# New orders for all four engines and all banks in a vision tower kernel, and a signal of its own for GpSimd's remainders

## The diff under test

The four lists are made anew: the same steps, each once, in other orders, and other banks for the products. The first lines of each list are shown here. Among the moves: on TensorE `tok:2` stands ahead of `tr0:0`, `tr0:1` ahead of `k:0.0`, `gm` ahead of `den:0`, and `S:2` stands after group 2 of keys and queries instead of right behind `S:1`; on VectorE `wl:0` and `wl:1` stand ahead of `hF:0` and `hF:1`, and `st0:0` after both; on GpSimd `xl:2` stands ahead of `rs0:0`, and four `maskadd` steps ahead of `pb:0`; on ScalarE `spread` comes first, and `xa0:1` ahead of `ch:0`. In both versions VectorE makes the remainders of pixel tiles 0 and 1 and GpSimd those of tiles 2 to 8. GpSimd's now count up a semaphore of their own, `x_lo_pool_ready`, and the readers (TensorE, and the queue that reloads the pixel buffer) wait on the counter of the engine that made the tile.

```diff
--- before.py
+++ after.py
@@ -60,56 +60,56 @@
 
 
 PE_ORDER = """
-spread:@0 tok:0@1 tok:1@2 tr0:0@3 tok:2@4 k:0.0@5 k:0.1@6 q:0.0@7 q:0.1@0 tr0:1@1 v:0@2 tok:3@3 den:0@5 S:0@6720 v:1@1
-tr0:2@4 gm:@3 bc:0@5670 av:0@2 k:1.0@1 k:1.1@3 q:1.0@4 q:1.1@0 tr0:3@5 v:2@6 S:1@7214 S:2@6035 v:3@2 den:1@7 av:1@1
-tok:4@4 bc:1@0635 av:2@7 wo:0@2 wo:1@4 tr0:4@0 tok:5@3 tr1:0@5 k:2.0@6 k:2.1@1 ffn:0@7 tr1:1@2 q:2.0@4 tok:6@0 ffn:1@3
-q:2.1@5 tr0:5@6 zt:0@2 v:4@1 lo:0 S:3@4025 tok:7@1 k:3.0@7 den:2@6 k:3.1@0 av:3@4 bc:2@2516 tok:8@7 tr2:0@0 q:3.0@1
-q:3.1@2 wo:2@5 S:4@6047 ga:0@1 zt:1@5 v:5@2 sc:0@1 den:3@0 lo:1 av:4@6 pt:0@5 bc:3@4710 vv:0@3 wo:3@6 S:5@5014 pv:0@7
-tr2:1@2 v:6@3 tr1:2@6 tr0:6@0 ga:1@5 ffn:2@2 sc:1@6 av:5@1 S:6@4753 tr1:3@0 wo:4@6 ffn:3@1 pt:1@0 tr3:0@4 zt:2@7
-tr0:7@6 vv:1@0 lo:2 av:6@3 k:4.0@5 k:4.1@4 tr1:4@7 pv:1@6 q:4.0@0 q:4.1@2 ffn:4@3 tr2:2@5 zt:3@7 tr0:8@6 v:7@4 lo:3
-ga:2@7 vv:2@5 sc:2@1 v:8@4 zt:4@7 rk:0@5 lo:4 pt:2@1 den:4@0 tr2:3@7 k:5.0@4 out:0@2 bc:4@6351 k:5.1@0 pv:2@2 q:5.0@7
...
+spread:@0 tok:0@1 tok:1@2 tok:2@3 tr0:0@4 tr0:1@5 k:0.0@6 k:0.1@7 tok:3@0 q:0.0@1 q:0.1@2 v:0@4 v:1@5 gm:@6 den:0@3
+tr0:2@7 S:0@0124 tr0:3@5 k:1.0@3 k:1.1@7 q:1.0@6 q:1.1@0 av:0@1 bc:0@2435 tok:4@7 v:2@6 v:3@0 den:1@7 S:1@6234 tok:5@5
+tr0:4@0 bc:1@7126 av:1@3 k:2.0@4 k:2.1@5 q:2.0@0 q:2.1@1 wo:0@2 S:2@6734 tok:6@5 tok:7@2 tr0:5@0 S:3@1673 tr1:0@4
+den:2@5 av:2@2 k:3.0@0 k:3.1@4 v:4@1 wo:1@6 bc:2@5237 av:3@0 q:3.0@4 q:3.1@2 tr0:6@3 wo:2@5 v:5@7 ffn:0@0 S:4@6452
+tok:8@1 tr1:1@4 tr1:2@6 den:3@2 zt:0@5 av:4@4 tr0:7@6 lo:0 bc:3@3752 v:6@4 k:4.0@6 k:4.1@0 S:5@1235 wo:3@7 q:4.0@4
+tr2:0@6 q:4.1@0 tr0:8@1 v:7@2 av:5@3 ffn:1@5 v:8@4 den:4@0 k:5.0@3 k:5.1@1 ga:0@6 vv:0@7 wo:4@2 zt:1@0 bc:4@3671
+tr1:3@4 lo:1 ffn:2@0 S:6@2136 sc:0@7 q:5.0@5 q:5.1@4 tr1:4@1 v:9@2 av:6@3 S:7@6514 den:5@7 v:10@3 ffn:3@2 zt:2@5
+tr2:1@6 pt:0@7 lo:2 ga:1@5 pv:0@6 vv:1@7 av:7@1 bc:5@4056 zt:3@7 wo:5@1 lo:3 tr2:2@7 sc:1@3 S:8@1045 tr3:0@6 ga:2@2
...
 """
 ACT_ORDER = """
-first:0 spread: first:1 first:2 xh:1 wh:0 wh:1 xh:2 wh:2 xa0:0 ch:0 xa0:1 xh:3 ka:0.0 ka:0.1 qa:0.0 qa:0.1 ch:1 sp:0.0
-sp:0.1 lora2: xa0:2 ch:2 gcp: rb:0 xa0:3 ka:1.0 wvhalf: qa:1.0 qa:1.1 ka:1.1 sp:1.0 sp:1.1 ch:3 xh:4 rb:1 xh:5 xa0:4
-ch:4 xa1:0 xh:6 c1:0 xa1:1 ka:2.0 ka:2.1 c1:1 le:0 qa:2.0 xa0:5 gt:0 xh:7 qa:2.1 zc:0 sp:2.0 sp:2.1 ch:5 le:1 gt:1
-xh:8 xa0:6 ka:3.0 ka:3.1 rb:2 xa2:0 c2:0 qa:3.0 qa:3.1 sp:3.0 sp:3.1 ea:0 zc:1 xa0:7 ex:0 pc:0 rb:3 ev:0 xa2:1 xa1:2
-c2:1 c1:2 ch:6 xa0:8 ea:1 le:2 xa1:3 gt:2 ex:1 c1:3 xa3:0 pc:1 c3:0 zc:2 ch:7 le:3 ev:1 gt:3 xa1:4 ka:4.0 ka:4.1 c1:4
-xa2:2 qa:4.0 qa:4.1 zc:3 ch:8 c2:2 le:4 ea:2 gt:4 ev:2 ex:2 zc:4 sp:4.0 xa2:3 kr:0 pc:2 sp:4.1 ka:5.0 c2:3 rb:4 ka:5.1
-xa2:4 qa:5.0 qa:5.1 c2:4 xa3:1 ea:3 ea:4 c3:1 sp:5.0 ex:3 ex:4 sp:5.1 pc:3 pc:4 ev:3 rb:5 xa1:5 ev:4 c1:5 xa1:6 xa3:2
-le:5 c1:6 c3:2 xa3:3 gt:5 c3:3 le:6 xa1:7 zc:5 gt:6 kr:1 zc:6 xa1:8 c1:7 xa3:4 kr:2 xa2:5 c3:4 le:7 c1:8 c2:5 gt:7
...
+spread: first:0 first:1 first:2 xh:1 wh:0 wh:1 xh:2 wh:2 xh:3 xa0:0 xa0:1 ch:0 ch:1 ka:0.0 lora2: ka:0.1 qa:0.0 qa:0.1
+sp:0.0 sp:0.1 xa0:2 wvhalf: xa0:3 ch:2 gcp: ch:3 xh:4 ka:1.0 ka:1.1 qa:1.0 qa:1.1 sp:1.0 xh:5 sp:1.1 rb:0 xh:6 xa0:4
+ch:4 rb:1 xh:7 ka:2.0 ka:2.1 qa:2.0 qa:2.1 sp:2.0 sp:2.1 xa0:5 xh:8 xa1:0 ch:5 c1:0 ka:3.0 ka:3.1 rb:2 xa0:6 qa:3.0
+qa:3.1 sp:3.0 ch:6 sp:3.1 xa1:1 le:0 xa1:2 gt:0 c1:1 c1:2 xa0:7 zc:0 ch:7 rb:3 ka:4.0 ka:4.1 xa2:0 xa0:8 qa:4.0 qa:4.1
+ch:8 sp:4.0 sp:4.1 c2:0 le:1 ka:5.0 ka:5.1 gt:1 ea:0 ev:0 xa1:3 zc:1 rb:4 c1:3 le:2 xa1:4 qa:5.0 qa:5.1 c1:4 sp:5.0
+sp:5.1 gt:2 xa2:1 ex:0 zc:2 c2:1 pc:0 le:3 ea:1 gt:3 ev:1 xa2:2 zc:3 rb:5 xa3:0 c2:2 c3:0 ex:1 ea:2 xa1:5 ev:2 xa2:3
+pc:1 c1:5 c2:3 ex:2 ea:3 ev:3 pc:2 xa3:1 xa1:6 c3:1 c1:6 le:4 ex:3 gt:4 pc:3 le:5 zc:4 gt:5 le:6 xa3:2 gt:6 zc:5 c3:2
+xa1:7 kr:0 c1:7 xa2:4 zc:6 kr:1 xa3:3 c2:4 xa1:8 c3:3 le:7 xa2:5 c1:8 gt:7 ea:4 xa2:6 ev:4 zc:7 c2:5 c2:6 le:8 ea:5
...
 """
 DVE_ORDER = """
-zeros: first:0 first:1 first:2 xl:1 bias: hF:0 st0:0 wl:0 mv0:0 wl:1 hF:1 st0:1 mv0:1 wl:2 cl:0 kf:0.0 cm:0.0 kf:0.1
-qf:0.0 cm:0.1 vp:0 qf:0.1 cl:1 hF:2 st0:2 mv0:2 hF:3 fl:0 st0:3 mk:0.0 mv0:3 mk:0.1 vp:1 cl:2 an:0 kf:1.0 cm:1.0
-qf:1.0 vp:2 qf:1.1 kf:1.1 cm:1.1 cl:3 mk:1.0 mk:1.1 mk:2.0 mk:2.1 fl:1 vp:3 hF:4 st0:4 mv0:4 an:1 an:2 h1:0 st1:0 h1:1
-mv1:0 st1:1 mv1:1 cl:4 hF:5 st0:5 mv0:5 kf:2.0 lg:0 cm:2.0 kf:2.1 gr:0 cm:2.1 z:0 lg:1 qf:2.0 hF:6 qf:2.1 vp:4 h2:0
-st0:6 st2:0 mv0:6 mv2:0 gr:1 cl:5 z:1 mk:3.0 mk:3.1 hF:7 fl:2 kf:3.0 kf:3.1 cm:3.0 cm:3.1 an:3 hF:8 st0:7 qf:3.0 mv0:7
-h1:2 qf:3.1 st1:2 mk:4.0 mk:4.1 sm:0 fl:3 h2:1 an:4 st2:1 pr:0 mv2:1 vp:5 mv1:2 st0:8 h1:3 mv0:8 st1:3 mk:5.0 mk:5.1
-h3:0 vp:6 mv1:3 st3:0 lg:2 cl:6 sm:1 gr:2 mv3:0 an:5 z:2 mk:6.0 h1:4 mk:6.1 st1:4 pr:1 lg:3 mv1:4 cl:7 gr:3 h2:2 xk:0
-st2:2 z:3 mv2:2 an:6 xr:0 kf:4.0 h3:1 cm:4.0 kf:4.1 lg:4 cm:4.1 h2:3 vp:7 st2:3 gr:4 mv2:3 st3:1 z:4 sm:2 qf:4.0 vp:8
...
+zeros: first:0 first:1 first:2 xl:1 bias: wl:0 wl:1 hF:0 hF:1 st0:0 wl:2 mv0:0 st0:1 mv0:1 cl:0 cl:1 kf:0.0 cm:0.0
+hF:2 kf:0.1 st0:2 cm:0.1 mv0:2 hF:3 st0:3 qf:0.0 mv0:3 qf:0.1 vp:0 vp:1 fl:0 cl:2 mk:0.0 mk:0.1 kf:1.0 cl:3 kf:1.1
+cm:1.0 qf:1.0 cm:1.1 qf:1.1 hF:4 st0:4 vp:2 mv0:4 vp:3 fl:1 an:0 mk:1.0 mk:1.1 hF:5 cl:4 st0:5 mv0:5 an:1 kf:2.0
+cm:2.0 kf:2.1 h1:0 qf:2.0 st1:0 qf:2.1 mv1:0 mk:2.0 mk:2.1 cm:2.1 hF:6 hF:7 st0:6 cl:5 mk:3.0 fl:2 an:2 mk:3.1 kf:3.0
+kf:3.1 mv0:6 cm:3.0 cm:3.1 an:3 h1:1 st0:7 st1:1 qf:3.0 mv1:1 mv0:7 h1:2 qf:3.1 st1:2 vp:4 mv1:2 lg:0 mk:4.0 gr:0
+mk:4.1 z:0 cl:6 vp:5 fl:3 an:4 cl:7 h2:0 hF:8 st2:0 st0:8 mv2:0 mv0:8 vp:6 kf:4.0 cm:4.0 kf:4.1 mk:5.0 mk:5.1 qf:4.0
+qf:4.1 cm:4.1 an:5 cl:8 lg:1 h1:3 vp:7 st1:3 fl:4 gr:1 kf:5.0 mv1:3 cm:5.0 z:1 kf:5.1 vp:8 cm:5.1 h1:4 st1:4 h2:1
+mv1:4 st2:1 lg:2 mv2:1 mk:6.0 gr:2 mk:6.1 qf:5.0 qf:5.1 sm:0 an:6 vp:9 mk:7.0 z:2 fl:5 pr:0 mk:7.1 lg:3 h2:2 st2:2
...
 """
 POOL_ORDER = """
-ident: heads: mask: maskadd:0 maskadd:1 pb:0 pb:1 maskadd:2 rs0:0 xl:2 rs0:1 hb:0 maskadd:3 xl:3 pb:2 qk:0.0 qk:0.1
-pb:3 rs0:2 hb:1 pb:4 hb:2 rs0:3 pb:5 pb:6 pb:7 pb:8 hb:3 maskadd:4 qk:1.0 maskadd:5 qk:1.1 xl:4 maskadd:6 maskadd:7
-rs0:4 xl:5 rs1:0 hb:4 rs1:1 xl:6 rs0:5 hc:0 hc:1 hb:5 maskadd:8 xl:7 qk:2.0 rs0:6 qk:2.1 xl:8 hb:6 rs2:0 qk:3.0 rs0:7
-qk:3.1 hb:7 rs2:1 rs1:2 rs0:8 hc:2 hb:8 rs1:3 rs3:0 hc:3 xd:0 rs1:4 hc:4 rs2:2 rs2:3 qk:4.0 qk:4.1 rs3:1 rs2:4 o:0
-xd:1 qk:5.0 qk:5.1 rs1:5 hc:5 rs1:6 rs3:2 rs3:3 hc:6 xd:2 rs1:7 xd:3 hc:7 rs1:8 rs3:4 hc:8 rs2:5 rs2:6 xd:4 o:1 o:2
-rs2:7 rs2:8 rs3:5 rs3:6 xd:5 xd:6 rs3:7 rs3:8 xd:7 o:3 xd:8 o:4 o:5 o:6 o:7
+ident: heads: mask: maskadd:0 maskadd:1 maskadd:2 maskadd:3 pb:0 pb:1 maskadd:4 xl:2 rs0:0 rs0:1 xl:3 hb:0 hb:1 pb:2
+pb:3 pb:4 pb:5 rs0:2 qk:0.0 qk:0.1 rs0:3 pb:6 hb:2 hb:3 pb:7 pb:8 xl:4 maskadd:5 qk:1.0 qk:1.1 xl:5 rs0:4 maskadd:6
+hb:4 xl:6 rs0:5 xl:7 maskadd:7 qk:2.0 rs1:0 hb:5 qk:2.1 hc:0 xl:8 maskadd:8 rs0:6 hb:6 qk:3.0 rs1:1 qk:3.1 rs1:2 hc:1
+rs0:7 hc:2 hb:7 rs2:0 rs0:8 hb:8 qk:4.0 qk:4.1 rs1:3 hc:3 rs1:4 rs2:1 hc:4 qk:5.0 qk:5.1 rs2:2 rs3:0 rs1:5 rs2:3 xd:0
+hc:5 rs3:1 rs1:6 hc:6 xd:1 rs3:2 rs1:7 xd:2 hc:7 rs2:4 rs3:3 rs1:8 rs2:5 o:0 hc:8 rs2:6 xd:3 o:1 rs2:7 rs2:8 rs3:4
+rs3:5 xd:4 rs3:6 rs3:7 xd:5 xd:6 o:2 o:3 rs3:8 xd:7 o:4 xd:8 o:5 o:6 o:7
 """
 
 
@@ -245,7 +245,7 @@
             "headmask_ready", "mask01_ready", "maskadd_ready", "zeros_ready", "bias_ready", "parity_ready",
             "pick_ready", "pick_turned", "spread_ready", "lora_doubled", "g_mm", "g_ready", "wv_halved",
 
-            "pos_ready", "x_hi_ready", "x_lo_ready", "tok_mm", "hF_ready", "xn0_lo_ready", "k_mm", "k_min", "k_exp",
+            "pos_ready", "x_hi_ready", "x_lo_ready", "x_lo_pool_ready", "tok_mm", "hF_ready", "xn0_lo_ready", "k_mm", "k_min", "k_exp",
             "kT_ready", "q_mm", "q_min", "q_exp", "qT_ready", "v_mm", "vpad_ready", "qs_ready", "kcum_ready",
             "qk_ready", "den_mm", "den_floor", "rden_ready", "rdenb_mm", "rdenb_ready", "s_mm", "s_masked", "av_mm",
             "attnT_ready", "wo_mm", "hbo_ready", "h1_ready",
@@ -266,6 +266,14 @@
 
             return PIECES + i
 
+        on_dve = [i for i in range(1, NT) if f"xl:{i}" in DVE_ORDER.split()]
+
+        def x_split(i):
+
+            if i == 0 or i in on_dve:
+                return s["x_lo_ready"], PIECES + sum(j <= i for j in on_dve)
+            return s["x_lo_pool_ready"], sum(j not in on_dve for j in range(1, i + 1))
+
...
         block = ctx.enter_context(nc.Block())
 
         @block.sync
@@ -276,7 +284,7 @@
 
             def load_next_x(i):
 
-                sp.wait_ge(s["x_lo_ready"], split_count(i - NX))
+                sp.wait_ge(*x_split(i - NX))
                 load_x(i)
 
             def load_w(n, dst, signal):
@@ -402,7 +410,7 @@
             def x_lo_step(i):
                 pool.wait_ge(s["x_hi_ready"], split_count(i))
                 nc.gpsimd.tensor_tensor(x_lo[:, i % 2, :, :], xT[:, i % NX, :, :], x_hi[:, i % 2, :, :].bitcast(F32),
-                                        ALU.subtract).then_inc(s["x_lo_ready"], 1)
```

(23 more changed lines are left out.)

14 lines of the change are left out of this document (8 added, 6 removed).

## The program it belongs to

```python
h = patches @ W_proj.T + b_proj + pos_emb
h = h + linear_attention(ln(h))      # elu(x)+1 features of q and k, 16 heads of 16, causal sums over 36 tokens
h = h + ffn(ln(h))                   # base + router softmax over 8 (bf16) times rank 8 LoRA
h = h + causal_softmax_attention(ln(h))   # one head of 256, Q, K, V without bias
h = h + channel_mix(ln(h))           # token shift with mu_r, mu_k; sigmoid(r) * (relu(k)**2 @ W_v)
```

## The kernel as it stood

| | before |
|---|---|
| time, median of 3 | 184.25 us |
| profiled execution | 184.31 us |
| its span | 182.6 us |
| TensorE (PE) busy | 165.3 us, 91% |
| VectorE (DVE) busy | 118.9 us, 65% |
| ScalarE (ACT) busy | 104.1 us, 57% |
| GpSimd (POOL) busy | 105.7 us, 58% |
| mean granted TensorE clock | 0.972 |

### Profiler output for the unedited kernel

How to read it: one execution, slowest core, us unless ns; L and a number is a source line. 1 busy time by engine, 2 the same in 40 slices (tenths; PEclk the granted TensorE clock), 3 DMA queues, 4 the chain that set the end, 5 groups by cost and what they waited for, 6 DMA issues and landing times.

```text
span 182.6 us, 4546 instructions
## 1 busy us (share of the span) xinstructions
PE 165.3 (91%) x1612; PEld 144.1 (79%) x1612; DVE 118.9 (65%) x375; ACT 104.1 (57%) x298; POOL 105.7 (58%) x239
## 2 busy tenths in 40 slices
PE   1647899949999989999999999999999999999992
...
PEclk9996789996999999999999999999999999999999
...
## 3 DMA queue, kind: packets, MB, share of 16 engines
...
q10 hardware_dynamic: 10, 0.18, 0.3%
...
## 4 chain that ended last, share of the span: by engine, by line
PE 80%; ACT 5%; POOL 3%; DMA 3%; SPq 3%; DVE 3%; issue 2%; ACTq 0%
PE bank L488 37%; PE bank L483 22%; PE bank L558 6%; PE bank L599 5%; PE bank L524 4%; DMA xT<-in_x_dram 3%; PE bank L639 2%; POOL x_lo L404 2%; PE bank L585 2%; ACT qs L807 2%; SPq L299 2%; PE bank L671 1%; PE bank L573 1%; SPq L301 1%; ACT qk L793 1%
## 5 line engine op out<-in xcount | busy, mean ns | idle before, releaser
L765 ACT ACTIVATE ln_xn<-h,ln_nb,ln_rs 128x256 f32<-128x256 f32 x36 | 21.6, 601 | 12.9 <-POOL ln_nb L417 12.6
L411 POOL TENSOR_SCALAR ln_ve<-ln_mv 128x1 f32<-128x1 f32 x36 | 8.6, 239 | 29.7 <-DVE ln_mv L955 27.5
L1013 DVE TENSOR_TENSOR S<-bank,mask 108x432 f32<-108x432 f32 (+1 forms) x44 | 23.0, 583 | 2.1 <-PE bank L558 2.0
L414 POOL TENSOR_TENSOR ln_rs<-ln_ve,mhalf 128x1 f32<-128x1 f32 x36 | 20.5, 569 | 3.0
L483 PE MATMUL bank<-wp_hi,x_hi 128*128 128x256 f32 x48 | 15.1, 314 | 3.2 <-DVE x_lo L937 2.2
L949 DVE BATCH_NORM_STATS2 ln_st<-h 128x6 f32<-128x256 f32 x36 | 14.9, 418 | 0.4
L524 PE MATMUL bank<-ident,ln_xn 128*128 128x128 f32 x72 | 13.6, 277 | 1.2 <-ACT ln_xn L765 1.1
L558 PE MATMUL bank<-qs,kx 32*108 32x216 f32 (+1 forms) x176 | 11.8, 392 | 3.2 <-ACT qs L807 3.2
L483 PE MATMUL bank<-wp_lo,x_hi 128*128 128x256 f32 x48 | 14.6, 304 | 0.0
L483 PE MATMUL bank<-wp_hi,x_lo 128*128 128x256 f32 x48 | 14.6, 304 | 0.0
L483 PEld LDWEIGHTS bank<-wp_hi,x_hi 128*128 128x128 f32 x48 | 9.9, 206 | 4.4 <-DVE x_lo L937 2.4
...
## 6 DMA issues: line engine op xcount, KB each, us to landing
...
```

The costliest lines, as they stand in the source:

```text
L411: nc.gpsimd.tensor_scalar(L.ve[:, i:i + 1], L.mv[:, i, 1:2], LN_EPS, None, ALU.add).then_inc(L.pre_done, 1)
L414: nc.gpsimd.tensor_tensor(L.rs[:, i:i + 1], L.ve[:, i:i + 1], mhalf[:, :], ALU.pow).then_inc(L.rstd_done, 1)
L765: nc.scalar.activation(L.xn[:, i % 2, :], h[:, i, :], ACT.Identity, bias=L.nb[:, i:i + 1], scale=L.rs[:, i:i + 1]).then_inc(L.xn_done, 1)
L1013: nc.vector.tensor_tensor(S[0:t, u % 2, j, :, 0:t], bank[BANK[f"S:{u}"][j]][0:t, 0:4 * t].rearrange("p (h t) -> p h t", h=4), mask01[0:t, ...
```

## Measured

The kernel now needs 2.5% less time.

The kernel after takes 179.46 us (median of 4, 179.32 to 179.51) against 184.24 us (median of 4, 183.63 to 185.72) for the kernel before: a ratio of 0.9751, 95% interval 0.9711 to 0.9791. The profiled execution took 179.51 us with a span of 177.7 us, 4.9 us less than before. The forecast was 180.2 us. In every ratio here, runs over 1.5% above the fastest run of the same kernel are left out.

The account below looks back on a forecast made before the run. TensorE was taken as the bound, 165.3 us busy in 182.6 us. Of 4.1 us idle plus 1.8 us clock, 5.9 us, about two thirds would go: 184.25 - 4.0 = 180.2 us, 8 times in 10 between 176.3 and 186.0 us.

Parts of the forecast that it names:

- The limit and the kind of gain: Whole kernel: TensorE bounds it, 165.3 us busy in 182.6 us; only its idle time and low-clock time can be given back.
- The price of the wait's place: Around 40 us: TensorE waits 2.39 us for ScalarE's spread queries; the clock of 0.91 in 40 to 60 us costs 1.8 us.
- Two thirds of the removable 5.9 us, some 4 us: TensorE from 35 to 80 us: 4.1 us idle plus 1.8 us of clock are removable, about two thirds expected back.
- I take the start as even: Start: earlier tok:2 against two weight splits before the first residual and a first layer norm about 2 to 3 us later.
- the low clock of the start: TensorE, 20 to 25 us: the granted clock runs at 0.66, worth 1.7 us.
- The end as before: After 160 us: last tanh, product, sum and store stay behind the last product; TensorE idles 3.3 us either way.
- The way to a slower time: In-order queue, ScalarE or VectorE above all, waits; first keys 2 us late, clock falls, 187 us; slower by over 1%: 0.18.

## Review

### Why the prediction was right, and what it had wrong

- **The limit and the kind of gain: right.** The prediction said that TensorE bounds the kernel and that the change can give back only its idle time and its time at a low clock. TensorE's busy time is 165.3 us before and 164.8 us after, while the span fell from 182.6 to 177.7 us: its idle time fell by 4.4 us, from 17.3 to 12.9 us.

- **The main cause of the measured outcome.** In the old order TensorE came to score products whose queries ScalarE had not finished, with too few other products ahead of them (2.39 us of waiting), and to four shorter waits up to 65 us. The new order puts a pixel product and two value products ahead of the score products. TensorE's idle time from 35 to 80 us fell from 4.1 to 0.1 us, and the granted clock in 40 to 60 us, 0.91 before, is 1.00. With the score product of unit 1 put back ahead of those three products in the new orders, and ScalarE's and VectorE's steps around it moved to match, the kernel took 184.5 us (median of 10; one run took 180.77 us, the others 183.74 us or more). In the profiled execution TensorE waited 2.14 us there and the granted clock was 0.51 in 40 to 47 us; the same products took 4.9 us longer than in the kernel after, 2.1 us of waiting and 2.8 us of clock. With the new signal alone in the old orders no change of the time is shown (ratio 0.9982, 0.9928 to 1.0035). That the four shorter waits went by the same means was not tested one by one.

- **The price of the wait's place (2.4 us of waiting plus 1.8 us of clock): right for the execution that was profiled, but the clock's part is not fixed.** In another execution of the old orders the same wait of 2.39 us was followed by no fall, and the 32 score products took 1.73 us and not 3.10 us; that execution took 182.98 us. Beside the 184.2 us median this puts about 3.5 of the 4.8 us gained down to waits, less what the start lost (182.98 - 179.46), and some 1.3 us to the clock; it is an estimate from one execution.

- **"Two thirds of the removable 5.9 us, some 4 us": the sum was near, its terms were not.** The prediction gave no reason for the share of two thirds. The stretch of 35 to 80 us gave back nearly all: 4.1 - 0.1 = 4.0 us of waits and 1.8 us of clock, 5.8 us. Against that stands a start that was no even trade. Two errors of opposite sign, 1.8 us too little here and 0.8 us too much there, brought the forecast within 0.8 us of the time, and that nearness is in part luck.

- **"I take the start as even": wrong.** The prediction set two weight splits on VectorE and a first layer norm 2 to 3 us later against an earlier pixel product of tile 2, without adding them up. The first residual ran 2.0 us later (16.06 us against 14.06 us), but the layer norm 3.8 us later, at 21.15 us, since its constants were complete at 20.85 us only: VectorE's residual of tile 1 stands ahead of the statistics of tile 0 and waits 1.59 us for TensorE's pixel product of tile 1, which the prediction left out. But TensorE did not wait for the layer norm, as it had the pixel product of tile 2 to do until 22.53 us. That product started 0.6 us earlier than before (18.52 us against 19.12 us) and took 4.0 us against 3.0 us, since its parts started 0.21 us apart, half speed, from first to last. So the low clock of the start, which the prediction priced at 1.7 us and left out of its sum without a reason, did not go away. Behind the pixel product came the transposes of two tiles and a wait of 0.63 us, 1.4 us together, and so the first key product starts at 23.91 us; before, at 22.14 us. Of these 1.8 us about 0.3 us is work drawn ahead (the transpose of tile 1), and 0.7 us came back at once, since the first two key products took 1.4 us there (23.91 to 25.30 us) and 2.1 us before (22.14 to 24.20 us), when the clock was low; about 0.8 us are lost. 5.8 us won less 0.8 us lost are 5.0 us, near the 4.9 us by which the span fell. Whether the old start would have been better under the new orders is open: grafted on, it made GpSimd late with the queries' product, TensorE waited 2.77 us for it, to 34.6 us, and the kernel took 184.42 us.

- **The end as before (3.3 us idle after 160 us): right.** It is 3.4 us now.

- **The way to a slower time (a step in a queue that is not ready, and a fall of the clock behind it, 187 us): it did not happen here, but it is real.** With two pixel products of the old order brought forward by hand and four of GpSimd's mask tables put directly ahead of a root that TensorE waits for, the kernel took 187.71 us. With all pixel products moved one place, the wait before the score products fell to 0.27 us and a wait of 1.68 us came back 31 us later: 184.82 us, no gain. With that place supplied as well, four shorter waits of 3.0 us together followed: 185.95 us. So none of these three edits to the old orders lifted the gain out; in the kernel after TensorE idles 0.16 us of the 136 us from 24 to 160 us, against 4.11 us before. Which of its other moves and banks it needs for that is open.
